# Cross-attention PV products taken for two quads in every second slot, with six probability buffers instead of four

### What does this kernel compute?

```python
def _L0_xattn_ref(q, k, v, mask, Wq, bq, Wk, bk, Wv, bv, Wo, bo):
    NUM_HEADS, D_K = 16, 16
    Q, K, V = proj(q, Wq, bq), proj(k, Wk, bk), proj(v, Wv, bv)   # (B, heads, S, 16)
    scores = jnp.einsum('bhqd,bhkd->bhqk', Q, K) / math.sqrt(D_K)
    scores = jnp.where(mask, scores, jnp.float32(-1000000000.0))
    probs = jax.nn.softmax(scores, axis=-1)
    attn = jnp.einsum('bhqk,bhkd->bhqd', probs, V)
    attn = attn.transpose(0, 2, 1, 3).reshape(B, S, D_MODEL)
    return attn @ Wo.T + bo
...
x = x + _L0_attn_ref(_layernorm(x), ...)
x = x + _L0_xattn_ref(_layernorm(x), ctx_1024, ctx_1024, mask_1x1xSxS2_bk0, ...)
x = x + _L0_ffn_ref(_layernorm(x), ...)
```

### What does the change do?

In cross-attention, `probs_v` does nothing for an even quad, and for an odd quad n it makes the products of quads n-1 and n, one after the other, with one count of `pv_ps` for each. The probability buffers become a ring of six that runs on over groups and over both attentions; every place that took `n % 4` of `probs` takes the new `ring`. Exp of quad n now waits for quad n-6: for the transposition in self-attention, and for the PV in cross-attention. The experts keep four buffers of the ring for their GELU output (`hid`). The scratch memory set aside for dynamic DMA descriptors is set to 8192 bytes. The number and the operands of the matmuls are unchanged.

```diff
     return STAGED * (g - (r == 0))
 
 
+RING = 6
+
+
+def ring(ph, g, n):
+
+    return (QUADS * (GROUPS * ph + g) + n) % RING
+
+
 def build(nc, x, ctxT, mask, pieces, gateT, biases, rows, out):
     with ExitStack() as ctx:
         def sb(name, shape, dt):
...
               arena[:, KEYS + 2048:KEYS + 4096].rearrange("p (s k t) -> p s k t", s=2, k=KD)]
         XA = arena[:, 8192:10240].rearrange("p (s k t) -> p s k t", s=2, k=KD)
         gate = sb("gate", [P, KD, 2, EXPERTS], F32R)
-        probs = sb("probs", [P, 4, 512], F32)
+        probs = sb("probs", [P, RING, 512], F32)
         xs = sb("xs", [P, GROUPS * TILES, D], F32)
         xn = sb("xn", [P, TILES, D], F32)
         craw = sb("craw", [P, KD * GT], F32)
...
         GELU_AHEAD = (0, 1)
         LOW_AHEAD = (0, 1)
 
+        def hid(m):
+
+            return probs[:, ring(1, GROUPS - 1, QUADS - RING + m % 4), :]
+
         def raw_expert(m):
 
             return early[m % 3] if m < EARLY else wst[:, m % 4, :]
...
                 pe.wait_ge(normed, nth(SLOT, ph, g, n))
                 pe.wait_ge(pt_lo, nth(SLOT_F1, ph, g, n - 1))
                 for u in range(4):
-                    mm = pe.transpose(T[:, u * P:(u + 1) * P], probs[:, n % 4, u * P:(u + 1) * P],
+                    mm = pe.transpose(T[:, u * P:(u + 1) * P], probs[:, ring(ph, g, n), u * P:(u + 1) * P],
                                       ident[:, :])
                 mm.then_inc(pt_ps, 1)
 
             def probs_v(ph, g, n):
 
+                if ph == 1 and n % 2 == 0:
+                    return
                 c = n // 2
                 pe.wait_ge(pt_lo, nth(SLOT_F1, ph, g, n))
-                if ph == 0 or n % 8 == 0:
+                if ph == 0 or n % 8 == 1:
                     pe.wait_ge(o_sum, nth(OUT_F1, ph, g, (n if ph == 0 else n // 8) - 1))
                 if ph == 0:
                     cp = c // 2
...
                         mm = pe.matmul(O[0:DH1, u * P:(u + 1) * P], v4[:, 0, :],
                                        PT[:, n % 2, 1, u * P:(u + 1) * P], start=False, stop=True,
                                        skip_group_check=True)
+                    mm.then_inc(pv_ps, 1)
                 else:
-                    if n in (0, 2):
+                    if n in (1, 3):
                         pe.wait_ge(v_lo, nth(VJ_F1, ph, g, n // 2))
-                    r, i, b = n // 8, n % 8 // 4, n % 4
-                    for u in range(4):
-                        mm = pe.matmul(O[32 * u:32 * u + 32, b * P:(b + 1) * P],
-                                       V2[:, b, 4 * r + u, 32 * i:32 * i + 32],
-                                       probs[:, n % 4, u * P:(u + 1) * P],
-                                       start=i == b == 0, stop=i == 1, skip_group_check=True)
-                mm.then_inc(pv_ps, 1)
+                    for m in (n - 1, n):
+                        r, i, b = m // 8, m % 8 // 4, m % 4
+                        for u in range(4):
+                            mm = pe.matmul(O[32 * u:32 * u + 32, b * P:(b + 1) * P],
+                                           V2[:, b, 4 * r + u, 32 * i:32 * i + 32],
+                                           probs[:, ring(ph, g, m), u * P:(u + 1) * P],
+                                           start=i == b == 0, stop=i == 1, skip_group_check=True)
+                        mm.then_inc(pv_ps, 1)
 
             def project_out(ph, g, c, tiles):
 
...
 
             def exp_probs(ph, g, n):
                 act.wait_ge(maxed, nth(SLOT, ph, g, n))
-                if ph == 0:
-                    act.wait_ge(pt_ps, nth(SLOT_F4, ph, g, n - 4))
-                else:
-                    act.wait_ge(pv_ps, nth(SLOT_F2, ph, g, n - 4))
+                if ph == 0 and not (opening(g) and n < RING) or ph == 1 and g == 0 and n < RING:
+                    act.wait_ge(pt_ps, nth(SLOT_F4, ph, g, n - RING))
+                elif ph == 1:
+                    act.wait_ge(pv_ps, nth(SLOT_F2, ph, g, n - RING))
                 for u in range(4):
-                    last = act.activation(probs[:, n % 4, u * P:(u + 1) * P],
+                    last = act.activation(probs[:, ring(ph, g, n), u * P:(u + 1) * P],
                                           S[n % 2][:, u * P:(u + 1) * P], ACT.Exp,
                                           bias=nm[:, n % 4, u:u + 1], accum_out=rsum[:, n % 4, u:u + 1])
                 last.then_inc(exped, 1)
...
                     act.wait_ge(pv_ps, nth(SLOT_F2, ph, g, n - 2))
                     act.activation(PT[:, n % 2, 0, :], T[:, :], ACT.Copy).then_inc(pt_hi, 1)
                 else:
-                    act.activation(probs[:, n % 4, :], T[:, :], ACT.Copy).then_inc(pt_lo, 1)
+                    act.activation(probs[:, ring(ph, g, n), :], T[:, :], ACT.Copy).then_inc(pt_lo, 1)
 
             def out_first(ph, g, n):
                 if ph == 0:
...
                 act.wait_ge(f1_ps, nth(MSTEP, 2, g, m))
                 act.wait_ge(h_lo, nth(MSTEP_F4, 2, g, m - 4))
                 if isinstance(g, int) and g == 0 and m < 4:
-                    act.wait_ge(pv_ps, nth(SLOT_F2, 1, GROUPS - 1, QUADS - 4 + m))
-                act.activation(probs[:, m % 4, :], H[m % 4][:, :], ACT.Gelu,
+                    act.wait_ge(pv_ps, nth(SLOT_F2, 1, GROUPS - 1, QUADS - RING + m))
+                act.activation(hid(m), H[m % 4][:, :], ACT.Gelu,
                                bias=bias[:, B1 + m:B1 + m + 1]).then_inc(act_done, 1)
 
             def weights(ph, g, n):
...
                         hidden(g, m)
                     act.wait_ge(act_done, nth(MSTEP_F4, 2, g, m))
                     act.wait_ge(f2_ps, nth(MSTEP_F2, 2, g, m - 2))
-                    act.activation(PT[:, m % 2, 0, :], probs[:, m % 4, :], ACT.Copy).then_inc(h_hi, 1)
+                    act.activation(PT[:, m % 2, 0, :], hid(m), ACT.Copy).then_inc(h_hi, 1)
                     if isinstance(g, int) and g == 0 and m + LEAD < MCH:
                         expert_hi(m + LEAD)
                     if m == 12:
...
                     sub_lo(PT[:, n % 2, 1, :], T[:, :], PT[:, n % 2, 0, :], pt_lo)
                 elif n % 2 == 0:
                     dve.wait_ge(pt_ps, nth(SLOT_F4, ph, g, n))
-                    dve.tensor_copy(probs[:, n % 4, :], T[:, :]).then_inc(pt_lo, 1)
+                    dve.tensor_copy(probs[:, ring(ph, g, n), :], T[:, :]).then_inc(pt_lo, 1)
 
             def out_sum(ph, g, n):
                 c = n // 2
...
 
             def hidden_lo(g, m):
                 dve.wait_ge(h_hi, nth(MSTEP, 2, g, m))
-                sub_lo(PT[:, m % 2, 1, :], probs[:, m % 4, :], PT[:, m % 2, 0, :], h_lo)
+                sub_lo(PT[:, m % 2, 1, :], hid(m), PT[:, m % 2, 0, :], h_lo)
 
             def expert_lo(m):
                 at = m * 2 * PIECE
...
 
             def normalise(ph, g, n):
                 pool.wait_ge(inverted, nth(SLOT, ph, g, n))
-                p3 = probs[:, n % 4, :].rearrange("p (u c) -> p u c", u=4)
+                p3 = probs[:, ring(ph, g, n), :].rearrange("p (u c) -> p u c", u=4)
                 pool.tensor_tensor(p3, p3, rinv[:, n % 4, :].unsqueeze(2).to_broadcast([P, 4, P]),
                                    ALU.mult).then_inc(normed, 1)
 
...
     ctxT = f["ctx_1024"].reshape(GROUPS, GT, KD, P).transpose(0, 3, 2, 1)
     mask = f["mask_1x1xSxS2_bk0"].reshape(P, P)
 
-    nc = bacc.Bacc("TRN2", target_bir_lowering=False, num_devices=1)
+    nc = bacc.Bacc("TRN2", target_bir_lowering=False, num_devices=1,
+                   dynamic_dma_scratch_size=8192)
     arrays, args = {}, []
     for name, a in (("x", x), ("ctxT", ctxT), ("mask", mask), ("pieces", pieces), ("gateT", gateT),
                     ("biases", biases), ("rows", rows)):
```

### What did one profiled run look like?

The page is one execution under the profiler, slowest core; times in us unless marked ns, Lnnn a source line. Parts: engine busy times, 40 slices in busy tenths (PEclk is TensorE's granted clock), DMA queues, the critical chain, the costliest instruction groups (busy, mean ns, idle before and its releaser), DMA issues.

```text
span 878.2 us, 17332 instructions
## 1 busy us (share of the span) xinstructions
PE 844.6 (96%) x6043; PEld 745.0 (85%) x6043; DVE 536.9 (61%) x1127; ACT 600.9 (68%) x1724; POOL 304.1 (35%) x350
## 2 busy tenths in 40 slices
PE   8999999999999997999997999999999999999998
PEld 7899989989998986676666689998999999999997
DVE  6898898888889877677767564543233322332223
ACT  6999888878887874878788757654544446444643
POOL 5575656445564665575665520000000000000000
PEclk9999999999999998999999999999999999999999
DMA  6220000000000037465464232300000000000000
GB/s 207 84 62 25 1 1 2 1 1 1 1 25 1 1 77 188 118 148 148 118 157 99 71 89 87 101 1 25 2 1 1 24 0 0 0 25 1 1 1 25
DMA packets 22894, 42.25 MB, mean 48 GB/s; under 512 B 3352, under 2 KB 3872, under 8 KB 22816
## 3 DMA queue, kind: packets, MB, share of 16 engines
q1 hardware_dynamic: 21936, 40.64, 17.5%
q10 hardware_dynamic: 880, 0.60, 0.2%
HBM read 30.35 MB, written 10.49 MB: 47 GB/s over the span
## 4 chain that ended last, share of the span: by engine, by line
PE 77%; DVE 11%; ACT 6%; issue 3%; POOL 1%; SPq 1%; DMA 1%; POOLq 0%; ACTq 0%
PE Y L709 25%; PE A L709 24%; PE S L709 15%; PE T L829 5%; ACT probs L1122 3%; PE O L846 2%; DVE arena L1284 2%; DVE nm L1313 2%; PE O L849 1%; DVE xn L1236 1%; DVE probs L1326 1%; PE S L809 1%; PE O L857 1%; PE S L928 1%; DVE arena L1208 1%
## 5 line engine op out<-in xcount | busy, mean ns | idle before, releaser
L1208 DVE TENSOR_TENSOR PT<-probs,PT 128x512 fp32r<-128x512 f32 x128 | 89.7, 701 | 227.5 <-ACT PT L1188 227.5
L709 PEld LDWEIGHTS Y<-arena,PT 128*128 128x128 f32 x1536 | 199.9, 191 | 11.4 <-DVE PT L1208 1.4
L1122 ACT ACTIVATE probs<-S,nm 128x128 f32<-128x128 f32 x512 | 181.5, 370 | 35.6 <-DVE nm L1313 24.9
L709 PE MATMUL Y<-arena,PT 128*128 128x256 f32 x1536 | 203.9, 283 | 0.4
L1577 POOL TENSOR_TENSOR probs<-probs,rinv 128x512 f32<-128x512 f32 x128 | 133.5, 1047 | 157.3 <-DVE rinv L1318 157.0
L709 PE MATMUL A<-XT,arena 128*128 128x512 f32 x612 | 160.7, 397 | 1.4 <-DVE arena L1284 0.7
L1188 ACT ACTIVATE PT<-probs 128x512 fp32r<-128x512 f32 x128 | 80.8, 631 | 103.7 <-PE Y L709 103.3
L709 PEld LDWEIGHTS A<-XT,arena 128*128 128x128 f32 x612 | 107.8, 189 | 22.5 <-DVE arena L1284 3.9
L1313 DVE TENSOR_REDUCE nm<-S 128x4 f32<-128x512 f32 x128 | 87.5, 684 | 41.1 <-PE S L821 29.2
L1122 ACT ACTIVATION_READ_ACCUMULATOR probs<-S,nm 128x1 f32 x512 | 106.2, 207 | 0.0
L709 PE MATMUL S<-XT,arena 128*128 128x512 f32 x384 | 99.9, 395 | 0.0
(11 more groups left out here) (137 smaller groups left out, 1380.0 us busy)
## 6 DMA issues: line engine op xcount, KB each, us to landing
wst<-in_pieces SPq DMA_DIRECT2D x43, 256.0 KB, 2.6
stage<-arena SPq DMA_DIRECT2D x32, 256.0 KB, 2.3
arena<-stage SPq DMA_DIRECT2D x51, 128.0 KB, 4.1
arena<-stage SPq DMA_DIRECT2D x21, 256.0 KB, 3.9
craw<-in_ctxT SPq DMA_DIRECT2D x4, 512.0 KB, 4.0
out<-craw SPq DMA_DIRECT2D x8, 256.0 KB, 2.4
xs<-in_x SPq DMA_DIRECT2D x3, 512.0 KB, 4.3
craw<-in_pieces SPq DMA_DIRECT2D x6, 256.0 KB, 3.1
```

Source lines behind the costliest of these rows:

```text
L709: mm = pe.matmul(acc, lhs[a], rhs[b], start=first and i == 0, stop=last and i == 2, skip_group_check=shared)
L1122: last = act.activation(probs[:, n % 4, u * P:(u + 1) * P], S[n % 2][:, u * P:(u + 1) * P], ACT.Exp, bias=nm[:, n % 4, u:u + 1], accum_out ...
L1208: dve.tensor_tensor(out_, src, hi.bitcast(F32), ALU.subtract).then_inc(sem_, 1)
```

### How long did it take before?

| | before |
|---|---|
| device time, median of 3 runs | 880.85 us (880.67 to 881.14) |
| span of the profiled execution | 878.2 us |
| mean granted TensorE clock | 0.994 of full speed |
| PE busy | 844.6 us, 96% |
| PE weight loads (PEld) busy | 745.0 us, 85% |
| ACT busy | 600.9 us, 68% |
| DVE busy | 536.9 us, 61% |
| POOL busy | 304.1 us, 35% |
| PV products of cross-attention | 512, from 346.1 to 504.5 us |

### Did it help?

Run time stayed within half a per cent, down by 0.25%.

| | before | after |
|---|---|---|
| device time, median of 13 runs each | 880.51 us (878.9 to 881.91) | 878.23 us (876.69 to 880.73) |
| ratio to before, 95% interval | | 0.9975 (0.9967 to 0.9982) |
| span of the profiled execution | 878.2 us | 877.0 us |
| PE busy over the span | 844.6 us | 837.7 us |

The change makes the kernel faster by 0.25%, about 2.2 us (2.3 us between the medians); 5.8 us were forecast. The time lies within the range, the gain is less than half of the forecast one.

The account below looks back on a forecast made before the run. The prediction took PE to bound cross-attention, busy 36.6 us of a group's 40. Its terms, 8.6 - 3.3 + 0.5 = 5.8 us saved, gave 875.0 us, with a range of 870.5 to 879.0 us.

Parts of the forecast that it names:

- A visit to the narrow products has a fixed cost: PV in cross-attention: a visit takes 0.35 us; a second quad in it should cost only its 0.16 us of loads.
- A pair saves 0.27 us: PE in cross-attention: each pair saves 0.27 us, within 0.19 and 0.37; 32 pairs save 8.6 us, within 6.1 and 11.8.
- a good third, 3.3 us, is lost: Cross-attention: the saving is all PE time in a PE-bound stage; DVE's copies and ACT take back 3.3 us of 8.6.
- The six buffers give 0.5 us: ACT in cross-attention: most of its 7.7 us of waiting for PV goes, counted as 0.5 us since ACT follows PE.
- The other side: Cross-attention: second quad costs a full visit, odd slots' scores come up to 0.35 us later; about 883 us, chance of slower 0.06.

### Why the gain was right in kind and less than half in size

The main cause of the measured 2.2 us (878.23 us against 880.51, ratio 0.9975): PE leaves and enters the narrow form of its array, the one for the products of probabilities and V (PV) with their 32 output rows, once for two quads. That saves 0.34 us a pair where PE alone sets the pace, and of the eight pairs of a group only two lie in such a stretch. With those two pairs alone a steady group (the 40 us from quad 23 to 39, at a granted clock of 1.00) took 39.42 us against 40.17 before; with the other six alone it took 40.12, and with all eight 39.47. The other pairs' savings became waits of PE.

1. *A visit to the narrow products has a fixed cost, and a second quad in the same visit pays only its loads.* Right. From the first weight load of PV to the load of the mask product behind it, the visit of sixteen passes took 0.57 us, two visits of eight 0.35 us each; the load port is idle 0.17 us before and 0.20 us after the loads of either. Where the mask product now follows the transpositions directly, the port is not idle between them. The Trainium skill, "TensorEngine Tiling (Array Packing)", Key Properties, says that changing the tiling mode drains TensorE, while its tiles otherwise run independently. The trace agrees: idle time stands at both edges of the visit and not between its quads.

2. *A pair saves 0.27 us, within 0.19 and 0.37, and 32 pairs 8.6 us.* About right. Where PE alone is on the chain a pair saves 0.34 us: 0.13 to 0.14 in the visit itself (twice 0.35 against 0.57), and 0.20 in the mask product of the slot without PV, which takes 0.23 us on the chain when it follows the transpositions and 0.43 when it follows PV. That price for all 32 pairs would be 10.9 us, an estimate. PE's busy time fell by less, 6.9 us in the whole kernel (844.6 to 837.7) and 1.89 us in the steady group, 0.24 us a pair. The 8.6 us lie between the two.

3. *All of it is PE time in a stage that PE bounds, and a good third, 3.3 us, is lost.* This is the step that failed. Lost were 4.7 us of the 6.9 by which PE's busy time fell, or 8.7 of the 10.9 us of the estimate: the kernel kept 2.2 us, a third or a fifth, where nearly two thirds were forecast. The steady group kept 0.70 of 1.89 us, or of 8 x 0.34 = 2.72 us. The step rested on PE's busy time, 36.6 us of 40, against 32.3 for ACT and 28.9 for DVE. That share does not say that PE sets the pace. The chain of waits of the kernel before does say it: through most of a group it goes through other engines, exp on ACT (1.25 us for seven instructions of eight), the move of a projection on ACT (0.59) and on DVE, DVE's copy out of the bank T (0.69), elsewhere 3.66 us of layer normalisation on DVE, and only then the next transposition on PE; in two stretches of 5.7 and 5.9 us it is PE throughout. In these the steady group got shorter, by 0.33 us each, 0.66 of its 0.70 us. The Trainium skill, "Trainium Kernel Development and Optimization", Performance Expectations, calls matmul busy time a bad metric of how close a kernel is to roofline, because matmuls are pipelined, and prefers MFU and the busy share of the weight loads (LDWEIGHTS). The trace agrees as far as it goes: matmuls were busy 36.6 of the 40 us from 385 to 425 us, weight loads only 27.4.

4. *The six buffers give 0.5 us, since ACT's 7.7 us of waiting for PV go and ACT only follows PE there.* These waits were indeed worth little, and the amount was not seen: with the buffers alone the kernel took 879.76 us against 880.05 (ratio 0.9996, 0.9987 to 1.0006). ACT's 7.7 us of waiting for PV went, and its waiting for the transposed quad grew, from 23.3 us to 36.5, and to 31.8 in the changed kernel. But the sum missed what the buffers are for. With pairs and only four buffers exp stands still for the late PV, 41.5 us in 23 waits from 345 to 505 us, and the kernel took 931.32 us, a part of it perhaps by a lower granted clock (0.85 to 0.93 in its groups).

5. *The other side: nothing is saved, pairs push back the scores behind them, and the time ends at 883 us.* It did not come. The push back is there but small: from the slot without PV to the slot with the pair, quads 23 and 24 of the stage, the lead over the kernel before falls from 0.47 to 0.27 us, and the next slot gives that back and 0.33 us more.

What took the unpaid part was not ACT's exp alone. With the exp of a quad cut from eight instructions, 1.50 us together, to one of 0.68 (which leaves out the row sums and three of four maxima), PE was busy 38.4 us of 40, and the pairs still gave only 1.6 us (871.6 and 869.98 us, four runs each, intervals overlapping): three pairs in a row each paid 0.34 us, and then the lead was gone again, 1.58 us, of which PE waited 0.98 us for queries of the next group that came back by DMA. What a pair would be worth with exp, DVE's work and the DMA all out of the way was not tried.

### What carries over to other kernels?

Before pricing a saving on the busiest engine, follow the chain of waits through one whole period and count how many of the places that you touch stand in a stretch of that engine alone: in the steady group here 2 of 8, and two times 0.33 us is nearly all of its 0.70. Work that switches the array's form can be worth grouping, but look for the buffer that the delay holds up first: without two more buffers the same grouping cost 51 us instead of giving 2. And compare the starts of one recurring instruction in the two traces; steps show which places pay, where the times of single runs scatter by 3 us; compare stretches with the same granted clock.

### What was not expected of the hardware?

The return from the narrow form costs the next product too: the mask product of 512 columns took 0.43 us on the chain behind PV and 0.23 us behind the transpositions. Sixteen weight loads of 32 columns took 0.38 us, eight took 0.16, so the second quad's loads cost 0.22 us, more than the first's.

The granted clock fell near the end of the stage in both kernels, to a mean of 0.96 from 465 to 505 us before and 0.91 after. After, it was at 0.50, the lower of its two levels (1.2 GHz), from 481 to 484 us, behind 3 us in which PE was busy 1.16; before, it was 0.73 from 487 to 490 us, behind 6 us in which PE was busy 3.16. The kernel after was ahead by 2.45 us at quad 61 and by 1.94 us at quad 63, and its profiled execution ended 1.2 us ahead. Whether that lower clock belongs to the change is open: with two pairs a group the same stretch shows 1.00, with the other six 0.91, and with the six buffers alone 0.91.
